# Transformer block on one core: middle norms on ScalarE, gate in another bank, key traffic at other places

## What was changed

The six norms between the first and the last are normalised on ScalarE as `rstd * x + shift`; GpSimd works out `shift = -mean * rstd` in two more steps. The second batch's statistics are taken before the first query's split, and its input is loaded earlier. The gate of batches 0 to 2 uses `e_bank` instead of `side`. The eviction of the next batch's first norm and of its key, the key's store and fetch, and some masks and expert matmuls are put at other places. Six idle ("keep_clock") matmuls at the start go, and the load of `wmod` is issued one transfer sooner.

```diff
-    FILL_START, FILL_NORM, FILL_AFTER, ... = 10, 4, {"norm1": 3, "key": 2}, ...
+    FILL_START, FILL_NORM, FILL_AFTER, ... = 10, 0, {"norm1": 1, "key": 2}, ...
-    SIDE = {..., (0, 2): [("gate", 2)], ..., (2, 0): [("expert_back", 3)],
+    SIDE = {..., (1, 0): [("expert_back", 3)], ...
+    GATE, ONEHOT, CHOSEN = (0, 2), (1, 0), (1, 2)
+    LATER = {"norm1": (2, 0), "key": (4, 0)}
-    FEED = {(4, 0): 0, (4, 1): 1, (4, 2): 2, (5, 1): 3, (5, 2): 4, (6, 2): 5, (7, 0): 6, (7, 1): 7}
-    MASK_DVE = {(3, 0): [0], (3, 2): [2], (4, 0): [3], (4, 2): [4], (5, 0): [5]}
-    MASK_POOL = {(3, 0): [1], (5, 0): [6], (6, 0): [7]}
+    FEED = {(4, 0): [0], (4, 2): [1, 2], (5, 1): [3], (6, 2): [4, 5], (7, 0): [6], (7, 1): [7]}
+    MASK_DVE = {(3, 0): [0], (3, 2): [2], (4, 0): [3], (4, 2): [4]}
+    MASK_POOL = {(3, 0): [1], (5, 0): [5, 6], (6, 0): [7]}
-    N1_STATS, N1_ROOT, N1_END = (7, 0), (0, 0), (1, 0)
-    N2_STATS, N2_ROOT, N2_END = (6, 1), (6, 2), (7, 2)
-    STORE, FETCH = {(3, 2): 0, (4, 2): 1}, {(4, 0): 0, (5, 0): 1}
+    N1_STATS, N1_ROOT, N1_END = (7, 0), (0, 0), (1, 1)
+    N2_STATS, N2_ROOT, N2_END = (6, 1), (6, 2), (7, 1)
+    STORE, FETCH = {(3, 2): 0, (5, 0): 1}, {(4, 0): 0, (6, 2): 1}
...
 # GpSimd, newton_steps(n)
+                nc.gpsimd.tensor_scalar(minus_mean[:, :], meanvar[:, :, 0], -1.0, None, ALU.mult)
...
+                nc.gpsimd.tensor_tensor(shift[:, :], minus_mean[:, :], rstd[:, :], ALU.mult).then_inc(rstd_ready, 1)
 # ScalarE, after the tasks of a place
+                for name, n in tasks(g, k):
+                    if name not in LATER or n == 0:
+                        task(name, n)
+                for name, place in LATER.items():
+                    if batch_at(place, g, k, 1) is not None:
+                        task(name, g // 8 + 1)
+                for place, name, ahead, last in ((N1_END, "norm1", 1, B), (N2_END, "norm2", -1, B - 1)):
+                    if batch_at(place, g, k, ahead, last) is not None:
+                        b = g // 8 + ahead
+                        normalise(NORMS.index((name, b)), x_sb[:, b, :, :] if name == "norm1" else x1[:, b % 2, :, :])
+            def normalise(n, src):
+                act.wait_ge(rstd_ready, n)
+                act.wait_ge(side_filled, USE[NORMS[n - 1]] + 1)
+                for t in range(TT):
+                    last = nc.scalar.activation(normed[:, t, :], src[:, t, :], ACT.Identity, bias=shift[:, t:t + 1],
+                                                scale=rstd[:, t:t + 1])
+                last.then_inc(norm_done, 1)
 # VectorE: the first batch's start, then the places
+            dve.wait_ge(loaded_x1, 16)
+            begin_stats(x_sb[:, 1, :, :])
+            begin_root(1)
...
-                if batch_at(N1_END, g, k, 1) is not None: ... end_norm(...)
-                if batch_at(N2_END, g, k, -1, B - 1) is not None: ... end_norm(...)
+                if batch_at(GATE, g, k, -2, B - 1) is not None:
+                    dve.wait_ge(gate_filled, g // 8 - 1)
+                    choose(g // 8 - 2)
```

More of the change, by code:

```diff
@@ L60, in adaln_block @@
     RUNS = [(0, 3), (3, 2), (5, 1)]
-    FILL_START, FILL_NORM, FILL_AFTER, FILL_PLACE, FILL_TASK = 10, 4, {"norm1": 3, "key": 2}, 2, 1
+    FILL_START, FILL_NORM, FILL_AFTER, FILL_PLACE, FILL_TASK = 10, 0, {"norm1": 1, "key": 2}, 2, 1
     FILL_BACK = 2
@@ L75, in adaln_block @@
     P_AT = [0, 512, 1024]
-    SIDE = {(0, 0): [("norm2", 2)], (0, 2): [("gate", 2)], (1, 2): [("norm1", -1)], (2, 0): [("expert_back", 3)],
+    SIDE = {(0, 0): [("norm2", 2)], (1, 0): [("expert_back", 3)], (1, 2): [("norm1", -1)],
             (2, 2): [("query", -1)], (3, 2): [("key", -1)], (5, 0): [("value", -1)], (5, 2): [("attn", 1)],
             (6, 0): [("outproj", 1)]}
-    SIDE_LAST = {(8 * B, 0): [("norm2", B - 2)], (8 * B, 2): [("gate", B - 2)], (8 * B + 2, 0): [("expert_back", B - 3)],
+    SIDE_LAST = {(8 * B, 0): [("norm2", B - 2)], (8 * B + 2, 0): [("expert_back", B - 3)],
                  (8 * B + 2, 2): [("ew_rows", 0)], (8 * B + 5, 2): [("attn", B - 1)],
@@ L85, in adaln_block @@
                  (8 * B + 8, 1): [("gate", B - 1)]}
-    ONEHOT, CHOSEN = (1, 0), (1, 2)
-    FEED = {(4, 0): 0, (4, 1): 1, (4, 2): 2, (5, 1): 3, (5, 2): 4, (6, 2): 5, (7, 0): 6, (7, 1): 7}
-    MASK_DVE = {(3, 0): [0], (3, 2): [2], (4, 0): [3], (4, 2): [4], (5, 0): [5]}
-    MASK_POOL = {(3, 0): [1], (5, 0): [6], (6, 0): [7]}
-    FEED_LAST = {(4, 0): 0, (5, 1): 1, (5, 2): 2, (6, 1): 3, (6, 2): 4, (7, 0): 5, (7, 1): 6, (7, 2): 7}
+    GATE, ONEHOT, CHOSEN = (0, 2), (1, 0), (1, 2)
[3 more added lines that the diff above has]
+    MASK_POOL = {(3, 0): [1], (5, 0): [5, 6], (6, 0): [7]}
+    FEED_LAST = {(4, 0): [0], (5, 1): [1], (5, 2): [2], (6, 1): [3], (6, 2): [4], (7, 0): [5], (7, 1): [6], (7, 2): [7]}
     MASK_LAST = {(3, 1): range(0, 4), (4, 0): range(4, 8)}
@@ L114, in value_step, with batch_at @@
         return (u, late // 2) if 0 <= u < NP // 2 and late % 2 == 0 else None
-    def batch_at(place, g, k, ahead, last=B):
+    def batch_at(place, g, k, ahead, last=B, first=0):
         b = g // 8 + ahead
-        return b if (g % 8, k) == place and g >= 0 and 0 <= b < last else None
+        return b if (g % 8, k) == place and g >= 0 and first <= b < last else None
     def masks(g, k, pool):
@@ L128, in masks, with feeds, root_at @@
         return [(b, e) for e in (MASK_POOL if pool else MASK_DVE).get((g % 8, k), [])]
-    def feed(g, k, early=0):
-        g, k = divmod(3 * g + k + early, 3)
+    def feeds(g, k):
         b = g // 8 - 2
-        e = (FEED_LAST if b == B - 2 else FEED).get((g % 8, k))
-        return (b, e) if e is not None and 0 <= b < B - 1 else None
+        if g < 0 or not 0 <= b < B - 1:
+            return []
+        return [(b, e) for e in (FEED_LAST if b == B - 2 else FEED).get((g % 8, k), [])]
+    def root_at(g, k):
+        n1, n2 = batch_at(N1_ROOT, g, k, 1, B, 2), batch_at(N2_ROOT, g, k, -1, B - 1)
+        return ("norm1", n1) if n1 is not None else ("norm2", n2) if n2 is not None else None
     def tasks(g, k):
@@ L171, in by_act @@
         return emptied(USE[name, n] + 1)[1]
[L174 to L181, removed]
+    NORMS = [("norm1", 0), ("norm1", 1)] + [root_at(g, k) for g in range(LAST) for k in range(3) if root_at(g, k)] \
+        + [("norm2", B - 1)]
     ctx = ExitStack()
@@ L217, in adaln_block @@
         rstd = sb("rstd", [128, TT])
+        minus_mean = sb("minus_mean", [128, TT])
+        shift = sb("shift", [128, TT])
         newton = sb("newton", [128, TT])
@@ L325, in adaln_block @@
         onehot_ready = sem("onehot_ready")
+        gate_filled = sem("gate_filled")
         onehot_turned = sem("onehot_turned")
@@ L349, in _ @@
             sp.dma_start(c_sb[:, :], cT).then_inc(loaded_c, 16)
+            sp.dma_start(wmod_sb[:, :], wmod).then_inc(loaded_mod, 16)
             sp.dma_start(ident_sb[:, :], ident).then_inc(loaded_ident, 16)
-            sp.dma_start(wmod_sb[:, :], wmod).then_inc(loaded_mod, 16)
             for dst, src in ((wq_sb[:, :], wqT), (wk_sb[:, :], wkT), (wv_sb[:, :], wvT)):
                 sp.dma_start(dst, src).then_inc(loaded_attn, 16)
+            sp.dma_start(x_sb[:, 1, :, :], x[1].rearrange("(t p) d -> p t d", p=128)).then_inc(loaded_x1, 16)
             sp.dma_start(place_sb[:, :, :, :, :], place).then_inc(loaded_place, 16)
@@ L391, in _ @@
             sp.dma_start(identb_sb[:, :], identb).then_inc(loaded_identb, 16)
-            sp.dma_start(x_sb[:, 1, :, :], x[1].rearrange("(t p) d -> p t d", p=128)).then_inc(loaded_x1, 16)
             store_parts(0, 0)
@@ L464, in newton_steps @@
                     link(nc.gpsimd.tensor_scalar(newton[:, :], newton[:, :], -0.5, 1.5, ALU.mult, ALU.add))
[L465 to L468, removed]
+                    link(nc.gpsimd.tensor_tensor(rstd[:, :], rstd[:, :], newton[:, :], ALU.mult))
+                nc.gpsimd.tensor_tensor(shift[:, :], minus_mean[:, :], rstd[:, :], ALU.mult).then_inc(rstd_ready, 1)
             def split(s, b):
@@ L478, in _ @@
             nc.gpsimd.memset(idle_sb[:, :].bitcast(f32), 0.0).then_inc(idle_cleared, 1)
-            norms = 1
             pool.wait_ge(v_cleared, 2)
             nc.gpsimd.memset(v_aug[:, :, :, :, DH:DH + 1], 1.0).then_inc(v_cleared, 1)
+            newton_steps(1)
+            norms = 2
             for g in range(LAST):
@@ L513, in _ @@
                             split(1, b)
-                    if batch_at(N1_ROOT, g, k, 1) is not None or batch_at(N2_ROOT, g, k, -1, B - 1) is not None:
+                    if root_at(g, k):
                         newton_steps(norms)
@@ L531, in turned, with gate @@
                 return last
+            def gate(bank, n):
+                for t in range(TT):
+                    last = nc.tensor.matmul(bank[:, E * t:E * t + E], h2T[:, n % 2, 128 * t:128 * t + 128],
+                                            gw_sb[:, :], start=True, stop=True)
+                return last
             def feed_expert(e, b):
```

(47 more changed lines are left out.)

## The program it belongs to

```python
mod = (silu(c) @ wmod).reshape(4, 6, 1, 128)   # sa, ca, ga, sb, cb, gb; ga and gb then clamped away from 0
h = layernorm(x) * (1 + ca) + sa               # "norm1"
q, k, v = h @ Wq.T, h @ Wk.T, h @ Wv.T         # 16 heads of 8
s = q @ k.T / sqrt(8) - dist * slope[head]     # causal
x = x + ga * (softmax(s) @ v) @ Wo.T
h = layernorm(x) * (1 + cb) + sb               # "norm2"
e = argmax(h @ gate_w.T)
x = x + gb * (h + h @ expert_w[e].T)
```

## Where the time went without the edit

| | |
|---|---|
| time, median of 3 | 238.12 us (237.89 to 240.56) |
| the profiled execution | 241.87 us, span 240.1 us |
| busy in the span: TensorE, VectorE, ScalarE, GpSimd | 195.0, 187.4, 136.2, 87.8 us |
| busy from 100 to 110 us: the same four | 6.35, 9.76, 5.74, 5.43 us |
| busy from 160 to 170 us: the same four | 8.24, 9.90, 7.67, 4.00 us |
| chain that ended last | PE 49%, DVE 20%, issue 11%, ACT 10%, DMA 5% |

### One profiled run, no edit

How to read it: one execution, slowest core, us unless ns; L and a number is a source line. 1 busy time by engine, 2 the same in 40 slices (tenths; PEclk the granted TensorE clock), 3 DMA queues, 4 the chain that set the end, 5 groups by cost and what they waited for, 6 DMA issues and landing times.

```text
span 240.1 us, 6204 instructions
## 1 busy us (share of the span) xinstructions
PE 195.0 (81%) x2090; PEld 107.9 (45%) x2093; DVE 187.4 (78%) x794; ACT 136.2 (57%) x271; POOL 87.8 (37%) x174
## 2 busy tenths in 40 slices
PE   7975797657768789568789999898899978989793
PEld 2731322334434355335443554465445535545393
DVE  3658989848987868999879969989998962275775
ACT  8126046637758786748586656778664767641200
POOL 0000308622534892345259933423533452220000
PEclk9999999979999999999999999999999997699998
DMA  5939993856000384700504962005000000600011
GB/s 150 205 89 313 247 133 131 138 158 104 5 0 7 131 130 151 123 0 5 177 3 166 213 129 26 3 14 211 2 4 0 4 1 5 220 4 0 0 46 44
DMA packets 16655, 20.98 MB, mean 87 GB/s; under 512 B 1880, under 2 KB 13552, under 8 KB 16112
## 3 DMA queue, kind: packets, MB, share of 16 engines
q1 hardware_dynamic: 16624, 20.59, 35.6%
HBM read 13.08 MB, written 7.36 MB: 85 GB/s over the span
## 4 chain that ended last, share of the span: by engine, by line
PE 49%; DVE 20%; issue 11%; ACT 10%; DMA 5%; SPq 2%; POOL 1%; DVEq 0%
PE v_bank L695 11%; DVE scored L1006 9%; PE e_bank L541 7%; PE side L530 6%; PE b_bank L656 6%; ACT probs L837 6%; PE a_bank L646 3%; DVE normed L948 3%; DMA q_stack<-maxT 2%; PE side L566 2%; PE side L589 2%; PE side L594 2%; DMA wmod_sb<-wmod 2%; DVE maxima L1006 1%; DVE stats L901 1%
## 5 line engine op out<-in xcount | busy, mean ns | idle before, releaser
L1006 DVE CUSTOM_DVE_ANT_0 scored<-a_bank,causal_sb 128x512 bf16<-128x512 f32 (+3 forms) x256 | 111.6, 486 | 18.5 <-PE a_bank L646 17.8
L837 ACT ACTIVATE probs<-b_bank 128x512 f32<-128x512 f32 x178 | 85.1, 522 | 32.1 <-PE b_bank L656 30.5
L656 PE MATMUL b_bank<-q_stack,k_stack 63*128 63x128 bf16 (+2 forms) x414 | 54.3, 244 | 21.6 <-ACT probs L837 9.7
L492 POOL TENSOR_SCALAR_AFFINE_SELECT probs<-probs 128x512 f32<-128x512 f32 x64 | 40.3, 655 | 64.8 <-ACT probs L837 64.8
L646 PE MATMUL a_bank<-k_stack,q_stack 54*128 54x512 bf16 (+3 forms) x256 | 58.0, 305 | 4.6 <-DVE maxima L1006 3.4
L656 PEld LDWEIGHTS b_bank<-q_stack,k_stack 63*128 63x128 bf16 (+1 forms) x414 | 24.6, 94 | 56.6 <-ACT probs L837 35.8
L695 PE MATMUL v_bank<-probs,v_aug 128*32 128x128 f32 (+2 forms) x896 | 46.0, 331 | 0.0
L695 PEld LDWEIGHTS v_bank<-probs,v_aug 128*32 128x32 f32 x896 | 23.3, 111 | 18.1 <-issue 11.7
L541 PE MATMUL e_bank<-masked,ew_sb 128*128 128x512 f32 x48 | 25.0, 617 | 0.0
L646 PEld LDWEIGHTS a_bank<-k_stack,q_stack 54*128 54x128 bf16 x256 | 18.4, 94 | 11.2 <-DVE maxima L1006 6.7
L1006 DVE DVE_READ_ACCUMULATOR2_ANT maxima<- 128x1 f32 x256 | 21.0, 82 | 0.0
(11 more groups left out here) (130 smaller groups left out, 246.3 us busy)
## 6 DMA issues: line engine op xcount, KB each, us to landing
parts_scratch<-parts SPq DMA_DIRECT2D x8, 384.0 KB, 2.5
chosen<-onehot_scratch SPq DMA_DIRECT2D x3, 1024.0 KB, 4.7
q_stack<-parts_scratch SPq DMA_DIRECT2D x6, 384.0 KB, 6.1
k_stack<-parts_scratch SPq DMA_DIRECT2D x6, 384.0 KB, 6.2
parts_scratch<-parts SPq DMA_DIRECT2D x8, 256.0 KB, 2.8
parts_scratch<-parts SPq DMA_DIRECT2D x8, 128.0 KB, 2.8
q_stack<-maxT SPq DMA_DIRECT2D x64, 2.0 KB
out<-result SPq DMA_DIRECT2D x3, 256.0 KB, 4.0
```

What stands on the lines that cost most here:

```text
L492: nc.gpsimd.affine_select(out=diag, in_=diag, compare_op=ALU.is_ge, fill=0.0, base=0, pattern=[[0, TT], [1, 128]], channel_multiplier=-1)\
L656: return nc.tensor.matmul(bank_of_b(6 * g + 2 * k + h)[:, at:at + cols], k_stack[b % 2][lo:hi, k0:k0 + 128], q_stack[b % 2][lo:hi, q0:q0 + ...
L837: nc.scalar.activation(probs[:, u % 2, 2 * (g % 2) + par, P_AT[k]:P_AT[k] + WIDTH[k]], bank_of_b(n)[:, 0:WIDTH[k]], ACT.Exp).then_inc(b_em ...
L1006: last = nc.vector.tensor_tensor_reduce(out=scored[:, n % 4, at:at + keys], in0=a_bank[n % AB][:, at:at + keys], in1=causal_sb[:, T - keys:T],
```

## Expected

The prediction took VectorE and TensorE to bind together between the ramps. Its sum 2.0 + 1.5 + 6 - 4 gave 5.5 us saved and a forecast of 232.5 us, between 227.5 and 237.5.

## Measured

New time over old: 1.0286, so slower.

The changed kernel takes 246.03 us (median of 4, 245.22 to 247.59) against 239.34 us of the kernel before on the same chip: ratio 1.0286, interval 1.0187 to 1.0384. It is slower; whether by more than 2% isn't settled. The times of one kernel spread by some 3% (in the second set of runs the kernel before took 237.81 to 245.42 us), so what is compared are ratios, each against runs of the kernel before on the same chip, and they and the times given with them leave out runs that are over 1.5% above the fastest of their kernel.

The account below looks back on a forecast made before the run.

Parts of the forecast that it names:

- start: Around the first transposes and first query: dropping six of seven filler matmuls frees about 2.0 us.
- ramp: Second batch's statistics, some 1.8 us of VectorE, move to where it waits for the first query; counted as 1.5 us.
- VectorE's work: Between the ramps: 24 middle normalisations (9.7 us) and two masks (1.6 us) leave VectorE; 6 us counted, half of 11.3.
- ScalarE's wait: At three second norms ScalarE waits for the reciprocal root, score banks staying full: 1 to 2 us each, 4 us subtracted.
- What the prediction had feared most: ScalarE's wait at all six norms stops exponentials and TensorE: some 2.5 us each, 15 us against 11 gained, giving 242 us.

## Review

### Why the prediction was wrong

The prediction was 232.5 us and faster; the kernel took 246.03 us against 239.34 of the kernel before and was slower.

- **Main cause: the key's fetch, moved from place (5, 0) to (6, 2), lands after the next batch's first scores need it.** TensorE stands 4.48, 3.20 and 2.30 us at the start of batches 1, 2 and 3, 9.98 us in all. With that one entry put back they fell to 2.61 us, and the kernel took 234.89 us, 0.9819 of before (0.969 to 0.9949). With the key's store and fetch moved alone, in the kernel before, it took 1.0432 of before (1.0214 to 1.065).
- **The step that failed.** The prediction's sum had four terms (start, ramp, VectorE's work, ScalarE's wait) and none for the transfers that the change puts later, though the diff names them. The trace of the kernel before had the numbers: the fetch was issued at 52.18 us, its second half, issued near 52.5, took 6.8 us and landed near 59.3, and the first score that needs it ran at 59.81. There was some 0.5 us to spare at batch 1 (1.6 and 5.2 us at batches 2 and 3, worked out in the same way), and the change put the fetch five places later, one and two-thirds of a pair of heads. The new place also lies behind the next maxima in SyncE's program, and SyncE stood 7.6 us for those until ScalarE had made them. So the fetch was issued at 54.51 us, some 6 us after its data had landed in DRAM (the last store was issued at 43.9 us and landed in 4.4); with the entry put back it was issued at 48.94 us, as soon as they had. The Trainium skill, page "DMA: Bandwidth & Descriptors", section "Rules for kernel authors", says to issue a transfer early and to wait for it late. The trace agrees: the fetch issued 5.57 us earlier took the wait of 4.48 us away.
- **The clock fell behind the waits; how much of the loss is its own isn't shown.** TensorE was granted 1.00 from 60 to 70 us in the kernel before and 0.50, 1.2 GHz, in the changed kernel, right behind the wait of 4.48 us; with the fetch back it was 1.00 again. Behind the second and third wait it was 0.84 (110 to 120 us) and 0.88 (150 to 160 us), and 1.00 in both stretches with the fetch back. The Trainium skill, page "TensorE: Matmul & The Clock Gate", section "What's actually happening", says that the throttled state is the default and that activity releases it; this trace agrees (0.50 behind the idle time, 1.00 without it). With the fetch back the span is 11.3 us shorter: the three waits shrink by 7.37 us (4.48 + 1.60 + 1.29), 0.54 us was there ahead of them (a score at 47.34 against 46.80 us), and no run says what the remaining 3.4 us are; the granted clock, 0.929 over the whole span and 0.971 with the fetch back, is the likeliest part.
- **That VectorE's work in the stretches with norms lies on the path: right.** With the fetch in place, the kernel took 234.89 us with the six middle normalisations on ScalarE and 237.78 with them on VectorE: about 2.9 us. The prediction had given it 1 us or so (half of 9.7 us of VectorE's work, less 4 for waits), so this term was sized too small.
- **That ScalarE would stand for the root, with 1 to 2 us against each of three norms: right in kind, and near in size.** ScalarE waited 3.8 us for GpSimd in three pieces, the longest 2.07 us, all at the second norms. With the fetch in place TensorE still stood 1.60, 1.01 and 1.05 us behind those three, 3.7 us in all against the 4 of the prediction. What the prediction had feared most, 2.5 us lost at each of six norms, didn't come.
- **That leaving out six idle matmuls frees 2.0 us of the start: wrong.** With the fetch in place the first scores came at 18.70 us with these matmuls and at 18.88 without them. The first four lie in the shadow of VectorE's normalisation, whose transposes start at 8.84 us with them and at 8.78 without. Without them the granted clock of the first 20 us was lower (0.87 and 0.79, against 0.95 and 0.88 with them), and the first query's product took 2.04 us and not 1.73. The prediction had their price, 1.87 us for four, from one execution of the kernel before; with only the key's transfers moved, which leaves the start as it was, the same four took 1.02 us, and the first scores came at 17.57 us and not 19.98. So one and the same start differs by 2.4 us between two executions, and the 1.1 us by which it looked shorter in the changed kernel (19.98 to 18.91) can't be put down to the change. The earlier load of the modulation's weights hardly shows either: the products that wait for it start at 6.09 us in the changed kernel, at 6.15 before and at 6.04 with only the key's transfers moved. The gain of 1.5 us from the second batch's statistics wasn't tried alone.
- **The forecast would have been about right for the change without that one entry.** It forecast 0.976 of the time before (232.5 of 238.12); the kernel with the fetch back took 0.9819. That is partly luck: of its terms the 2.0 us of the start weren't found, and the norms gave some 2 us more than forecast.

### What to carry to other kernels

Where a change moves a transfer, take from the trace of before when it was issued, how long it took to land and when its first reader ran; what lies between the landing and the first reader is all that it may move. What stands ahead of a transfer in the program of the engine that issues it decides as well: behind something that waits for another engine it inherits that wait, here 7.6 us. And one bad entry can hide a good change: the same kernel was at 1.0286 with it and at 0.9819 without it.

### What the runs showed of the hardware

- A wait on a DMA stood in the list as "issue", under the product of another batch that happened to come next: 10.0 us in three pieces. What ended it had to be found by the landing times.
- One wait of 4.48 us was followed by a stretch of 10 us at a granted clock of 0.50, in which TensorE was 7.58 us busy.
- Four normalisations of 128x128 took 1.65 us on ScalarE, 0.41 us each in a row, as long as the 0.40 us mean on VectorE: moving them saved no work, it only put it on an engine that was busy for 57% of the span and not for 78%.
- The same start of the program, in two executions, brought the first scores at 19.98 and at 17.57 us; four idle matmuls took 1.87 us in the one and 1.02 us in the other.
